# ScalarE's evacuations and gates four signs later, the first layer norm by halves, and block scaling on GpSimd in a transformer-like kernel

## The chip, the cores and the metric

One Trainium2 chip, of which the kernel uses one core. The metric is the device time of one execution in microseconds (us). All arithmetic is float32 except where named. The engines are called by the profile's names where rows are meant: PE (TensorE), DVE (VectorE), ACT (ScalarE), POOL (GpSimd), SP (SyncE, which issues the DMAs).

## The reference

The input x is 1024 tokens (2 sequences of 512) by 512 features. Four stages follow one another, each with a layer norm before it and a residual addition behind it:

```python
x = x + attention(layernorm(x))      # 32 heads of 16, 8 key/value heads, rope, softmax
x = x + ffn(layernorm(x))            # silu(x @ dq(w1).T) * (x @ dq(w2).T), then @ dq(w3).T; hidden width 1376
x = x + mamba_scan(layernorm(x))     # convolution, softplus, a scan over time with 1024 x 16 states
x = x + lora_experts(layernorm(x))   # base matmul plus top-2 of 16 rank-64 experts
```

dq is a quantize-dequantize of the weights done in the kernel: each block of 64 weights is divided by its largest absolute value, each quotient is replaced by the nearest of 16 code values, and the result is multiplied by the block maximum again.

## The kernel before, in words

Each engine has one hand-written instruction stream (`block.vector`, `block.scalar`, `block.tensor`, `block.gpsimd`, `block.sync`); they meet by counting semaphores. Within an engine everything runs in program order, so a waiting instruction holds back all that stands behind it.

**Start.** SP issues the constants, the first half of x (4 tiles of 128 tokens), the q/k/v weights, the bias, the second half of x, then the feed-forward weights (L391 to L407). DVE waits for the constants, sets up some buffers (L477 to L482), and runs `layernorm(0)`: statistics of both halves (L442), then `normalise` of all 8 tiles (L461). PE transposes the 8 tiles (L1209, two PSUM banks in turn), ACT copies each to XNT (`evac_ln`, L1005), and only then does PE start the q/k/v matmuls (L1222 to L1231). DVE adds bias and rotates each tile (`rope`, L485), with pieces of weight preparation between (L552 to L558).

**Feed-forward.** A *unit* is a piece of weights that goes through quantization: (W12, h) is the 128-row tile h of w1 and w2 together (h = 0 to 10), (W3, k) two 128-column tiles of w3. The nearest code is found as a sum over 15 code edges: ACT writes sign(weight - edge) into one of four MARK buffers (`mark`, L1064), DVE adds step x mark to an accumulator (`edge`, L620). `mark(t)` waits until `edge(t - 4)` has freed its buffer (L1071). Three units are done early, during attention, by ACT and POOL; the 14 units of `LATE` are done in 210 steps t, where `ORDER` interleaves two units, so that one unit ends every 15 steps. `scaled(h)` on DVE (L612) multiplies a tile by its reciprocal block maxima, which `prepare(h)` (L528) has computed; `mark` of the tile's first edge waits for it by `nf_v` (L1069). One step behind a unit's last edge (at `t == LAST[unit] + 1`, L707) DVE multiplies the codes by the block maxima (`scale_codes`, L642, or `w3_finish`, L662). PE then transposes the unit (`turn_w12`, L1322; `turn_w3`, L1334), ACT copies the transposed weights out of PSUM (`evac_w12`, L1101; `evac_w3`, L1119), PE computes gate and up projections of the two sequences b = 0, 1 (`gate_up`, L1361), ACT applies silu (L1111), and DVE multiplies (`hidden`, L674). PE's third matmul (`out_part`, L1346) is added to x by DVE (`out_tile`, L679).

Where these stand between the steps comes from `plan()` (L73), a small model of times that returns `AT`, a step number for each. DVE runs `hidden(h, b)` behind `edge(AT - 1)`; ACT ran `evac` behind `mark(AT)` and `silu` behind `mark(AT - 1)`. For tile h = 2, for example, the last edge is step 36, `scale_codes` follows edge 37, ACT's evacuation follows mark 40, its first silu follows mark 45 and its second mark 49; DVE's hidden steps follow edges 45 and 49. Every tile from h = 2 on has this pattern, 8 edges between `scale_codes` and the first hidden step and 4 between the two.

```python
if t >= NMARK:
    act.wait_ge(edge_done[ORDER[t - NMARK][0] % 2], 2 * (TURN[t - NMARK] + 1))   # L1070, in mark(t); NMARK = 4
if t == AT["evac", (m, k)] and m == W12:                                          # L1130
    evac_w12(k)
if t == AT["hidden", h, b] - 1:                                                   # L1140
    silu(h, b)
```

POOL does `rstd` (inverse square roots for the layer norms), the additions of the early units (`sums`, L902) and the splitting of q and k during attention; between `rstd(1)` and `rstd(2)` (L967 to L969) it has the last `sums` and nothing else.

Of the kernel before, what the change touches and what calls it, by code (L numbers as in the profile page):

```python
# [17 lines left out]
ALU = mybir.AluOpType  # L18
# [158 lines left out]
def build(nc, x, cst, wqkv, bqkv, w1, w2, w3, w_in, conv, wx, lnw, wdt, acol, w_out, base_w, base_b, lora_a, lora_b, out):  # L177
    ctx = ExitStack()
    with ctx:
# [210 lines left out]
        def _(sp):  # L390
            sp.dma_start(C, cst).then_inc(ld_const, 16)  # L391
            xv = x.rearrange("(i p) e -> p i e", p=P)
            sp.dma_start(X[:, 0:TS_, :], xv[:, 0:TS_, :]).then_inc(ld_x[0], 16)
            sp.dma_start(WQ, wqkv.rearrange("(c p) n -> p c n", p=P)).then_inc(ld_qkv, 16)
            sp.dma_start(BQ, bqkv.broadcast_to([P, 768])).then_inc(ld_qkv, 16)
# [43 lines left out]
        def _(dve):  # L439
# [30 lines left out]

            def layernorm(k):
                for half in range(2):
                    statistics(k, half)
                normalise(k)


            dve.wait_ge(ld_const, 16)  # L477
            V.tensor_copy(identb, ident).then_inc(init_done, 1)
            V.memset(V1, 0.0).then_inc(init_done, 1)
            dve.wait_ge(init_done, 2)  # L480
            V.memset(V1[:, :, :, HD:HD + 1], 1.0).then_inc(init_done, 1)
            V.memset(QT[KROWS:KROWS + 2, :, REP, :], 1.0).then_inc(init_done, 1)  # L482
            layernorm(0)

# [67 lines left out]
            for i in range(NT):  # L552
                rope(i)
                if i == 1:
                    prepare(0)
                    first_tile()
                if i >= 3:
                    w3_prepare(i - 3)  # L558
# [51 lines left out]
            dve.wait_ge(pv_done, NG * TS_)  # L610

            def scaled(h):  # L612

                n = ht_rows(h)
                b3 = WR[0:n, h % RING].rearrange("p w (b k) -> p (w b) k", k=BLK)
                dve.wait_ge(am_done, h + 1)
                V.tensor_tensor(b3, b3, AM[0:n, h % RING, 3].unsqueeze(2).broadcast_to([n, 2 * E // BLK, BLK]), ALU.mult)\
                 .then_inc(nf_v, 1)

# [65 lines left out]

            scaled(1)
            statistics(1, 1)
# [15 lines left out]
            for t in range(LATE_STEPS + 1):  # L703
                if t < LATE_STEPS:
                    edge(t)
                for unit in LATE:
                    if t == LAST[unit] + 1:  # L707
                        finish_unit(unit)
                for h in range(2, NH):
                    if t == max(0, FIRST[W12, h] - 8):  # L710
                        scaled(h)
                    if h >= 4 and t == FIRST[W12, h] - 12:
                        prepare(h)
                for h, b in itertools.product(range(NH), range(NB)):
                    if t + 1 == AT["hidden", h, b]:
                        hidden(h, b)
                for rng, j in itertools.product(range(NR), range(NT)):
                    if t + 1 == AT["out", rng, j]:
                        out_tile(rng, j)
# [170 lines left out]
        def _(pool):  # L890
# [76 lines left out]
            rstd(1)  # L967
            sums(s0, EARLY_STEPS)
            rstd(2)  # L969

# [31 lines left out]
        def _(act):  # L1002
            own = Steps(act, act_step)

            def evac_ln(k):  # L1005
                for i in range(NT):
                    act.wait_ge(ln_tr, NT * k + i + 1)
                    A.activation(XNT[:, :, i * P:i * P + P], bank(6 + i % 2).rearrange("p (c t) -> p c t", c=EC), ACT.Copy)\  # L1008
                     .then_inc(ln_ev, 1)

            evac_ln(0)
            act.wait_ge(init_done, 4)
            for i in range(NT):
                act.wait_ge(rope_read, i + 1)
                base = (i % 2) * 2 * BANK + QK
                A.activation(V1[:, i, :, 0:HD], psum[:, base:base + KV * HD].rearrange("p (k d) -> p k d", d=HD), ACT.Copy)\
                 .then_inc(v_done, 1)
# [107 lines left out]

            for t in range(2, max(AT.values()) + 1):
                if t < LATE_STEPS:
                    mark(t)
                for u, (m, k) in enumerate([(W12, 0)] + LATE):
                    if t == AT["evac", (m, k)] and m == W12:  # L1130
                        evac_w12(k)
                    if t == AT["evac", (m, k)] and m == W3:
                        for p in PAIRS[k]:
                            evac_w3(p)
                for h in range(NH):
                    if t == AT.get(("evac_early", h)):
                        for p in W3_EARLY_AFTER[h]:
                            evac_w3(p)
                    for b in range(NB):
                        if t == AT["hidden", h, b] - 1:  # L1140
                            silu(h, b)
# [66 lines left out]
        def _(pe):  # L1208
# [9 lines left out]
            pe.wait_ge(ld_const, 16)  # L1218
            transpose_ln(0)

            pe.wait_ge(ld_qkv, 32)
            for i in range(NT):  # L1222
# [4 lines left out]
                for a, n in ((0, BANK), (BANK, 768 - BANK)):  # L1227
                    o_ = psum[:, (i % 2) * 2 * BANK + a:(i % 2) * 2 * BANK + a + n]
                    for c in range(EC):
                        mm = T.matmul(o_, XNT[:, c, i * P:i * P + P], WQ[:, c, a:a + n], start=(c == 0), stop=(c == EC - 1))  # L1230
                mm.then_inc(qkv_done, 1)  # L1231

            used = {"mt": 0, "qt": 0, "et": 0}
# [315 lines left out]
```

## Time and profile before

| | us |
|---|---|
| median of 3 runs (1543.31 to 1546.68) | 1545.12 |
| the profiled execution | 1545.77 |
| its span | 1544.0 |
| busy in the span: PE, DVE, ACT, POOL | 1260.4, 1170.4, 754.3, 557.5 |

The profiled execution lies 0.65 above the median; the 1.8 between its time and its span lies around the span. The span divides into start and first layer norm with the q/k/v projections (0 to 77), attention (77 to 361), a second layer norm (361 to 376), the feed-forward stage (376 to 733), the scan stage (733 to 1366) and the last stage. Three lines of the page lead the chain that ended last: the scan's POOL multiplication L997 with 15% of the span, the gate and up matmuls L1372 with 11%, the scan stage's projection L1407 with 7%. The busy shares are means over stages with different limits and don't say what a change in one of them is worth.

### The profile page before, as it was taken

To read this page: it belongs to the slowest core of one execution; us is meant where nothing else is said; L and a number is where in the kernel's file an instruction comes from. 1 tells how busy PE (TensorE), PEld (TensorE's weight loads), DVE (VectorE), ACT (ScalarE), POOL (GpSimd) and SP (SyncE) were. 2 spreads that over 40 slices of the span, in tenths; PEclk is the share of its full clock that TensorE was granted. 3 is DMA by queue.
4 is the path that set the end of the run, shared out by engine and by line. 5 is a ranking of instruction groups with operands and counts; after the bars stand their busy time and mean duration, and the time that the engine had idled before them with its cause. 6 is when DMAs were issued, how large, how long until landed. Compare 5 with 4: busy or idle time off the path is not lost.

```text
span 1544.0 us, 13237 instructions
## 1 busy us (share of the span) xinstructions
PE 1260.4 (82%) x3960; PEld 519.7 (34%) x3960; DVE 1170.4 (76%) x1540; ACT 754.3 (49%) x926; POOL 557.5 (36%) x566
## 2 busy tenths in 40 slices
PE   5778888877568788797999778778778778788998
PEld 3433333323233333333444222222222222234644
DVE  5978888858988989876333599999999999933311
ACT  1148888887776878761211354444444444400100
POOL 0276665631000000000000057877877877820000
PEclk9959999999788899899999778998998998999799
DMA  6000000000000000003000000000010000020000
GB/s 238 1 1 2 1 2 1 2 2 14 14 27 14 14 11 0 1 1 123 0 0 0 0 1 0 1 0 1 0 55 0 1 0 1 0 93 0 1 28 27
DMA packets 16741, 26.21 MB, mean 17 GB/s; under 512 B 7488, under 2 KB 7744, under 8 KB 15904
## 3 DMA queue, kind: packets, MB, share of 16 engines
q1 hardware_dynamic: 16672, 25.37, 4.7%
q8 instruction: 33, 0.54, 0.1%
q14 instruction: 36, 0.29, 0.1%
HBM read 23.13 MB, written 2.10 MB: 16 GB/s over the span
## 4 chain that ended last, share of the span: by engine, by line
PE 44%; DVE 18%; POOL 15%; issue 15%; ACT 5%; DMA 1%; POOLq 0%; DVEq 0%; SPq 0%; ACTq 0%
POOL arena L997 15%; PE psum L1372 11%; PE psum L1407 7%; PE psum L1507 4%; DVE arena L789 3%; DVE arena L635 3%; DVE arena L566 3%; PE psum L1453 3%; PE psum L1258 3%; PE psum L1287 2%; PE psum L1468 2%; PE psum L1357 2%; PE psum L1276 2%; PE psum L1215 1%; PE psum L1230 1%
## 5 line engine op out<-in xcount | busy, mean ns | idle before, releaser
L1453 PE MATMUL psum<-arena 128*128 128x512 f32 x512 | 307.9, 685 | 93.6 <-POOL arena L997 93.2
L997 POOL TENSOR_TENSOR arena<-arena 128x512 f32<-128x512 f32 x256 | 328.9, 1290 | 87.3 <-DVE arena L789 86.9
L789 DVE TENSOR_TENSOR_SCAN arena<-psum,arena 128x512 f32<-128x512 f32 x256 | 310.2, 1212 | 0.0
L1189 ACT ACTIVATE psum<-arena 128x512 f32<-128x512 f32 x256 | 176.9, 692 | 248.2 <-DVE arena L789 224.1
L1073 ACT ACTIVATE arena<-arena 128x1024 f32<-128x1024 f32 (+2 forms) x210 | 216.7, 1101 | 11.1 <-DVE arena L635 7.4
L635 DVE SCALAR_TENSOR_TENSOR arena<-arena 128x1024 f32<-128x1024 f32 (+2 forms) x182 | 207.1, 1190 | 10.4 <-ACT arena L1073 9.1
L566 DVE TENSOR_REDUCE arena<-psum 128x1 f32<-128x512 f32 x256 | 169.8, 685 | 41.7 <-PE psum L1258 39.4
L1372 PE MATMUL psum<-arena 128*128 128x512 f32 (+1 forms) x352 | 172.9, 654 | 8.6 <-ACT arena L1108 8.6
L1453 PEld LDWEIGHTS psum<-arena 128*128 128x128 f32 x512 | 92.6, 208 | 250.9 <-POOL arena L997 225.4
L782 DVE TENSOR_TENSOR arena<-arena,psum 128x512 f32<-128x512 f32 x256 | 169.4, 662 | 5.2 <-PE psum L1446 4.7
L896 POOL TENSOR_TENSOR arena<-arena 128x4 f32<-128x4 f32 x8 | 9.1, 1143 | 454.7 <-DVE arena L458 454.7
L1024 ACT ACTIVATE arena<-psum 128x1024 f32<-128x1024 f32 x128 | 126.2, 1021 | 39.8 <-PE psum L1276 39.7
L913 POOL TENSOR_TENSOR arena<-arena 128x1024 f32<-128x1024 f32 x42 | 98.8, 2352 | 107.5 <-ACT arena L1061 107.5
L1258 PE MATMUL psum<-arena 96*128 96x512 bf16 x256 | 104.4, 415 | 14.2 <-DVE arena L566 13.6
L1407 PE MATMUL psum<-arena 128*128 128x512 f32 x256 | 111.1, 592 | 0.8 <-ACT arena L1008 0.8
L1372 PEld LDWEIGHTS psum<-arena 128*128 128x128 f32 (+1 forms) x352 | 72.4, 209 | 103.5 <-issue 91.4
L1446 PE MATMUL psum<-arena 80*128 80x512 bf16 x256 | 105.7, 415 | 1.7 <-issue 1.4
L1276 PE MATMUL psum<-arena 98*128 98x512 bf16 x256 | 78.1, 389 | 16.5 <-ACT arena L1024 15.6
L1357 PE MATMUL psum<-arena 128*128 128x512 f32 (+1 forms) x176 | 80.3, 607 | 5.0 <-DVE arena L684 3.5
L976 POOL TENSOR_TENSOR arena<-arena 128x512 f32<-128x512 f32 x16 | 20.3, 1266 | 174.9 <-DVE arena L774 174.9
L1008 ACT ACTIVATE arena<-psum 128x512 f32<-128x512 f32 x32 | 19.1, 597 | 111.8 <-PE psum L1215 111.3
L737 DVE TENSOR_SCALAR arena<-psum,arena 128x1024 f32<-128x1024 f32 x8 | 10.7, 1343 | 78.2 <-PE psum L1407 78.2
(153 smaller groups left out, 1502.3 us busy)
## 6 DMA issues: line engine op xcount, KB each, us to landing
arena<-w SPq DMA_DIRECT2D x20, 256.0 KB, 3.4
arena<-w_in SPq DMA_DIRECT2D x1, 4096.0 KB, 13.0
arena<-w SPq DMA_DIRECT2D x1, 2752.0 KB, 18.1
arena<-x SPq DMA_DIRECT2D x2, 1024.0 KB, 9.0
arena<-arena SPq DMA_DIRECT2D x128, 1.0 KB, 1.7
arena<-w_out SPq DMA_DIRECT2D x1, 2048.0 KB, 8.9
arena<-lora_b SPq DMA_DIRECT2D x1, 2048.0 KB, 9.5
out<-arena SPq DMA_DIRECT2D x8, 256.0 KB, 2.0
```

What stands on the lines that cost most here:

```text
L566: V.tensor_reduce(MX[:, g % 2, t, j:j + 1], bank(n % 2), AXX, ALU.max, negate=True).then_inc(max_read, 1)
L635: V.scalar_tensor_tensor(acc, mark, step, acc, ALU.mult, ALU.add).then_inc(done, 2)
L782: V.tensor_tensor(DB[m % 3], DU[:, m // NS % 2, :], bank(m % 3), ALU.mult).then_inc(dbu_done, 1)
L789: V.tensor_tensor_scan(HS[m % 4], bank(3 + m % 3), DB[m % 3], 0.0, ALU.mult, ALU.add)\
L997: G_.tensor_tensor(G[:, m % GN, :], HS[m % 4], CR[:, m % NS, b * S:b * S + S], ALU.mult).then_inc(g_done, 1)
L1024: A.activation(PR[:, step % 3, 2 * q:2 * q + 2, :], bank(2 + 2 * q, 2).rearrange("p (j t) -> p j t", j=2), ACT.Exp, scale=HD ** -0.5)\
L1073: A.activation(like(MARK[:, t % NMARK], unit), src, ACT.Sign, scale=float(SIGNS[i][0]), bias=const("edge_bias", src.shape[0])[:, i:i + 1]) ...
L1189: A.activation(bank(3 + m % 3), D[:, k % 2, :], ACT.Exp, scale=AC[:, NS * (k // NB) + n:NS * (k // NB) + n + 1])\
L1258: T.matmul(bank(n % 2), QT[0:KROWS, g % 4, j, t * P:t * P + P], QT[0:KROWS, g % 4, REP, :], start=True, stop=True).then_inc(max_ps, 1)
L1372: mm = T.matmul(bank(2 + 2 * w + b)[0:n], DQT[:, h % 2, w, c, 0:n], XNT[:, c, b * S:b * S + S], start=(c == 0), stop=(c == EC - 1))
L1407: mm = T.matmul(bank(2 * half + b), WI[:, e, half * DI + c * P:half * DI + c * P + P], XNT[:, e, b * S:b * S + S], start=(e == 0), stop=(e ...
L1453: T.matmul(bank(6 + k % 2), ident, G[:, m % GN, :], start=(n == 0), stop=(n == NS - 1)).then_inc(ysum, 1)
```

## The change

1. SP issues the first half of x ahead of the constants. DVE does its memsets and the statistics of the first half ahead of the wait for the constants, normalises tiles 0 to 3, then does the statistics of the second half, tiles 4 and 5, and tiles 6 and 7 behind rope(0) and rope(1). PE transposes tiles 0 to 3, starts the q/k/v matmuls, and transposes tiles 4 to 7 between them; ACT's evacuations of tiles 5 to 7 stand between its copies of v.
2. `scaled(h)` for h = 1 to 10 moves from DVE to POOL, behind `rstd(1)` and the last `sums`, in one row.
3. In ACT's stream `evac_w12`, `evac_w3` and `silu` stand four signs later than `AT` says (`+ NMARK`). DVE's and PE's streams keep their places.

```diff
@@ -388,9 +388,9 @@
 
         @block.sync
         def _(sp):
-            sp.dma_start(C, cst).then_inc(ld_const, 16)
             xv = x.rearrange("(i p) e -> p i e", p=P)
             sp.dma_start(X[:, 0:TS_, :], xv[:, 0:TS_, :]).then_inc(ld_x[0], 16)
+            sp.dma_start(C, cst).then_inc(ld_const, 16)
             sp.dma_start(WQ, wqkv.rearrange("(c p) n -> p c n", p=P)).then_inc(ld_qkv, 16)
             sp.dma_start(BQ, bqkv.broadcast_to([P, 768])).then_inc(ld_qkv, 16)
             sp.dma_start(X[:, TS_:NT, :], xv[:, TS_:NT, :]).then_inc(ld_x[1], 16)
@@ -468,19 +468,16 @@
                     V.tensor_scalar(XN[:, i % 2, :], X[:, i, :], MV[:, i, 0:1], RSTD[:, i:i + 1],
                                     ALU.subtract, ALU.mult).then_inc(ln_xn, 1)
 
-            def layernorm(k):
-                for half in range(2):
-                    statistics(k, half)
-                normalise(k)
-
-
+            V.memset(V1, 0.0).then_inc(init_done, 1)
+            dve.wait_ge(init_done, 1)
+            V.memset(V1[:, :, :, HD:HD + 1], 1.0).then_inc(init_done, 1)
+            V.memset(QT[KROWS:KROWS + 2, :, REP, :], 1.0).then_inc(init_done, 1)
+            statistics(0, 0)
             dve.wait_ge(ld_const, 16)
             V.tensor_copy(identb, ident).then_inc(init_done, 1)
-            V.memset(V1, 0.0).then_inc(init_done, 1)
-            dve.wait_ge(init_done, 2)
-            V.memset(V1[:, :, :, HD:HD + 1], 1.0).then_inc(init_done, 1)
-            V.memset(QT[KROWS:KROWS + 2, :, REP, :], 1.0).then_inc(init_done, 1)
-            layernorm(0)
+            normalise(0, range(TS_))
+            statistics(0, 1)
+            normalise(0, (TS_, TS_ + 1))
 
             def rope(i):
                 base = (i % 2) * 2 * BANK
@@ -551,6 +548,8 @@
 
             for i in range(NT):
                 rope(i)
+                if i < 2:
+                    normalise(0, (TS_ + 2 + i,))
                 if i == 1:
                     prepare(0)
                     first_tile()
@@ -608,14 +607,6 @@
 
             dve.wait_ge(et_tr, NG)
             dve.wait_ge(pv_done, NG * TS_)
-
-            def scaled(h):
-
-                n = ht_rows(h)
-                b3 = WR[0:n, h % RING].rearrange("p w (b k) -> p (w b) k", k=BLK)
-                dve.wait_ge(am_done, h + 1)
-                V.tensor_tensor(b3, b3, AM[0:n, h % RING, 3].unsqueeze(2).broadcast_to([n, 2 * E // BLK, BLK]), ALU.mult)\
-                 .then_inc(nf_v, 1)
 
             def edge(t):
 
@@ -683,7 +674,6 @@
                     dve.wait_ge(x_ffn, n - NT + 1)
                 V.tensor_tensor(X[:, i, :], X[:, i, :], bank(6 + n % 2), ALU.add).then_inc(x_ffn, 1)
 
-            scaled(1)
             statistics(1, 1)
             dve.wait_ge(e_add, EDGES_N - 1)
             scale_codes(0, codes((W12, 0)))
@@ -707,8 +697,6 @@
                     if t == LAST[unit] + 1:
                         finish_unit(unit)
                 for h in range(2, NH):
-                    if t == max(0, FIRST[W12, h] - 8):
-                        scaled(h)
                     if h >= 4 and t == FIRST[W12, h] - 12:
                         prepare(h)
                 for h, b in itertools.product(range(NH), range(NB)):
@@ -966,6 +954,16 @@
             s0 = early(SLOT(NG, TS_))
             rstd(1)
             sums(s0, EARLY_STEPS)
+            def scaled(h):
+
+                n = ht_rows(h)
+                b3 = WR[0:n, h % RING].rearrange("p w (b k) -> p (w b) k", k=BLK)
+                pool.wait_ge(am_done, h + 1)
+                G_.tensor_tensor(b3, b3, AM[0:n, h % RING, 3].unsqueeze(2).broadcast_to([n, 2 * E // BLK, BLK]), ALU.mult)\
+                 .then_inc(nf_v, 1)
+
+            for h in range(1, NH):
+                scaled(h)
             rstd(2)
 
             def times_u(k):
@@ -1002,15 +1000,17 @@
         def _(act):
             own = Steps(act, act_step)
 
-            def evac_ln(k):
-                for i in range(NT):
+            def evac_ln(k, tiles=range(NT)):
+                for i in tiles:
                     act.wait_ge(ln_tr, NT * k + i + 1)
                     A.activation(XNT[:, :, i * P:i * P + P], bank(6 + i % 2).rearrange("p (c t) -> p c t", c=EC), ACT.Copy)\
                      .then_inc(ln_ev, 1)
 
-            evac_ln(0)
+            evac_ln(0, range(TS_ + 1))
             act.wait_ge(init_done, 4)
             for i in range(NT):
+                if i < TS_ - 1:
+                    evac_ln(0, (TS_ + 1 + i,))
                 act.wait_ge(rope_read, i + 1)
                 base = (i % 2) * 2 * BANK + QK
                 A.activation(V1[:, i, :, 0:HD], psum[:, base:base + KV * HD].rearrange("p (k d) -> p k d", d=HD), ACT.Copy)\
@@ -1123,21 +1123,21 @@
                 A.activation(DQ3[0:m, p, :].rearrange("p (j q r) -> p j r q", j=2, r=2),
                              bank(p % 2)[0:m].rearrange("p (j r q) -> p j r q", j=2, r=2), ACT.Copy).then_inc(w3_ev, 1)
 
-            for t in range(2, max(AT.values()) + 1):
+            for t in range(2, max(AT.values()) + NMARK + 1):
                 if t < LATE_STEPS:
                     mark(t)
                 for u, (m, k) in enumerate([(W12, 0)] + LATE):
-                    if t == AT["evac", (m, k)] and m == W12:
+                    if t == AT["evac", (m, k)] + NMARK and m == W12:
                         evac_w12(k)
-                    if t == AT["evac", (m, k)] and m == W3:
+                    if t == AT["evac", (m, k)] + NMARK and m == W3:
                         for p in PAIRS[k]:
                             evac_w3(p)
                 for h in range(NH):
-                    if t == AT.get(("evac_early", h)):
+                    if t == AT.get(("evac_early", h), -NMARK) + NMARK:
                         for p in W3_EARLY_AFTER[h]:
                             evac_w3(p)
                     for b in range(NB):
-                        if t == AT["hidden", h, b] - 1:
+                        if t == AT["hidden", h, b] + NMARK - 1:
                             silu(h, b)
 
             evac_ln(2)
@@ -1216,8 +1216,7 @@
                     mm.then_inc(ln_tr, 1)
 
             pe.wait_ge(ld_const, 16)
-            transpose_ln(0)
-
+            transpose_ln(0, range(TS_))
             pe.wait_ge(ld_qkv, 32)
             for i in range(NT):
                 pe.wait_ge(ln_ev, i + 1)
@@ -1229,6 +1228,8 @@
                     for c in range(EC):
                         mm = T.matmul(o_, XNT[:, c, i * P:i * P + P], WQ[:, c, a:a + n], start=(c == 0), stop=(c == EC - 1))
                 mm.then_inc(qkv_done, 1)
+                if i < TS_:
+                    transpose_ln(0, (TS_ + i,))
 
             used = {"mt": 0, "qt": 0, "et": 0}
 
```

## Rows read from the trace of the kernel before

**Rows 1.** The chain that ended last from 376 to 700, shares by line.
```profile
by line: PE psum L1372 53.4%; DVE arena L635 15.1%; issue 9.5%; ACT arena L1073 5.4%; PE psum L1331 5.0%; ACT arena L1108 2.1%; DVE arena L651 2.1%; DVE arena L684 1.8%; ACT arena L1117 1.1%; PE psum L1357 1.1%; ACT arena L1123 0.9%; PE psu
```
**Rows 2.** Busy time in a stretch: PE, PEld, DVE, ACT, POOL, then granted clock, DMA.
```profile
376.00:700.00 324.00, 249.15 (x589) 113.33 (x589) 283.21 (x311) 238.97 (x256) 0.00 (x0) 0.87 0.03 10
```
**Rows 3.** Timeline of DVE, one tile (h = 2): start, duration, what, [idle before].
```profile
433.09 1.29 DVE L651 TENSOR_TENSOR arena<-arena 128x512 f32<-128x512 f32 x2
434.51 0.69 DVE L632 TENSOR_SCALAR arena<-arena 128x1024 f32<-128x1024 f32 x1
435.12 8.21 DVE L635 SCALAR_TENSOR_TENSOR arena<-arena 128x1024 f32<-128x1024 f32 x7
445.70 0.69 DVE L677 TENSOR_TENSOR arena<-arena,psum 128x512 f32<-128x512 f32 x1 [2.38 <-ACT arena L1117]
446.79 4.63 DVE L635 SCALAR_TENSOR_TENSOR arena<-arena 128x1024 f32<-128x1024 f32 x4 [0.40 <-ACT arena L1073]
452.57 0.69 DVE L677 TENSOR_TENSOR arena<-arena,psum 128x512 f32<-128x512 f32 x1 [1.14 <-ACT arena L1117]
453.66 3.50 DVE L635 SCALAR_TENSOR_TENSOR arena<-arena 128x1024 f32<-128x1024 f32 x3 [0.40 <-ACT arena L1073]
```
**Rows 4.** Timeline of ACT, the same tile.
```profile
434.98 0.60 ACT L1108 ACTIVATE arena<-psum 128x512 f32<-128x512 f32 x1
436.33 5.29 ACT L1073 ACTIVATE arena<-arena 128x1024 f32<-128x1024 f32 x5
445.07 0.60 ACT L1117 ACTIVATE arena<-psum 128x512 f32<-128x512 f32 x1 [3.45 <-PE psum L1372]
```
**Rows 5.** Timeline of PE: gate and up matmuls of tiles 0, 2 and 3.
```profile
376.91 14.00 PE L1372 MATMUL psum<-arena 128*128 128x512 f32 x32 [1.82 <-ACT arena L1108]
...
436.49 15.42 PE L1372 MATMUL psum<-arena 128*128 128x512 f32 x32 [0.69 <-ACT arena L1108]
...
460.47 17.07 PE L1372 MATMUL psum<-arena 128*128 128x512 f32 x32 [0.69 <-ACT arena L1108]
```
**Rows 6.** Waits of DVE from 376 to 700: total us, times, longest.
```profile
DVE arena L677 <- ACT arena L1117: 27.8, 18, 3.8
DVE arena L635 <- ACT arena L1073: 9.1, 21, 0.8
```
**Rows 7.** Timeline of the start, several engines.
```profile
7.94 2.47 DVE L453 BATCH_NORM_STATS2 arena<-arena 128x6 f32<-128x512 f32 x4
...
15.17 2.47 DVE L453 BATCH_NORM_STATS2 arena<-arena 128x6 f32<-128x512 f32 x4 [4.28 <-DMA arena<-x]
...
18.21 1.24 POOL L896 TENSOR_TENSOR arena<-arena 128x4 f32<-128x4 f32 x1 [6.15 <-DVE arena L458]
...
25.18 36.28 PE L1230 MATMUL psum<-arena 128*128 128x512 f32 x112
...
46.03 0.97 DVE L490 TENSOR_TENSOR psum<-psum,arena 128x768 f32<-128x768 f32 x1 [0.28 <-PE psum L1230]
```
**Rows 8.** Timeline of ACT between attention and feed-forward.
```profile
363.12 2.19 ACT L1073 ACTIVATE arena<-arena 128x1024 f32<-128x1024 f32 x2 [3.37 <-DVE arena L617]
...
370.74 4.11 ACT L1008 ACTIVATE arena<-psum 128x512 f32<-128x512 f32 x6 [0.42 <-PE psum L1215]
```
**Rows 9.** Timeline of ACT and of DVE at the unit (W3, 3).
```profile
605.70 1.23 ACT L1123 ACTIVATE arena<-psum 128x512 f32<-128x512 f32 x2 [0.33 <-PE psum L1342]
...
612.61 0.68 DVE L684 TENSOR_TENSOR arena<-arena,psum 128x512 f32<-128x512 f32 x1
```
**Rows 10.** Groups of DVE from 376 to 700: the multiplications that move to POOL.
```profile
L617 DVE TENSOR_TENSOR arena<-arena 128x1024 f32<-128x1024 f32 (+1 forms) x9 | 10.9, 1216 | 0.0
```
**Rows 11.** POOL's and DVE's timeline, and line L591 (ns min/median/max).
```profile
333.72 2.35 POOL L913 TENSOR_TENSOR arena<-arena 128x1024 f32<-128x1024 f32 x1 [5.05 <-ACT arena L1061]
...
334.50 1.85 DVE L591 TENSOR_TENSOR arena<-arena 128x256 f32<-128x256 f32 x1
...
L591 DVE TENSOR_TENSOR arena<-arena x16: 424/1301/1853, 142.1 to 361.5; 128x256 f32<-128x256 f32 x16
```

## The prediction

> **What bounds the kernel now.** I read the chain that ended last for the feed-forward stretch first. It is led by the gate and up matmuls, L1372, with 53%; DVE's edge additions L635 have 15% [rows 1]. That surprises beside the busy times, where DVE leads with 283.21 of 324 and PE has 249.15 [rows 2]. So I followed one tile on three engines. DVE ends the tile's `scale_codes` at 434.38 (433.09 + 1.29), works through 8 edges until 443.33 (435.12 + 8.21), and then stands still for 2.38 until the silu is there [rows 3]. ACT made that silu at 445.07, after 3.45 idle for PE [rows 4]; PE had begun the gate and up matmuls at 436.49, released by ACT's evacuation [rows 5]. The second hidden step waits 1.14 in the same way [rows 3]. So each tile is a loop: scale_codes, transposes, ACT's evacuation, half a gate_up, silu, hidden, the second half, hidden, 3 edges, scale_codes of the next unit. PE's part of it sets the time, DVE waits 27.8 in it for silus [rows 6]. What must be watched is the time from scale_codes to PE's start: 434.38 to 436.49.
>
> At the start, PE begins q/k/v only at 25.18, after all 8 tiles are transposed, and DVE's rope(3) at 46.03 is the last that waits for PE [rows 7]; behind it DVE bounds until attention.
>
> The sum is made against the profiled execution, 1545.77, which is 0.65 above the median of the runs. A measurement of this kernel can tell about 0.2% from no change.
>
> **The evacuation four signs later.** Before, the evacuation of tile 2 stands behind mark 40, which waits for edge 36, an edge ahead of scale_codes; it ran at 434.98, at once [rows 4]. Now it stands behind mark 44, and mark 44 waits for edge 40, the third edge behind scale_codes. The first three edges there end at 434.51 + 0.61 + 2 x 1.14 + about 0.1 = 437.5 (0.61 is the start-to-start distance to 435.12, and 1.14 the pitch of the 7 that take 8.21) [rows 3]. Mark 44 then takes one sign, 1.06 (5.29 / 5) [rows 4], so the evacuation starts at 438.6 instead of 434.98. Its two halves now find both transposes ready and run without the short wait between them, so PE starts at about 439.7 instead of 436.49: **+3.2 a tile**. The edges on DVE give no cover, since DVE already waits at the end of this path. Ten tiles (h = 1 to 10) have it: 32.0; the last has short steps behind its scale_codes, where I take 2.5 for 3.2. Together **+31.3**. The bounds are 2.5 and 3.6 a tile, with and without the gap between the halves: 25 to 36.
>
> The silus four signs later cost nothing more: the silu of hidden step 46 stands behind mark 49, which waits for edge 45, and that is over at 443.33; plus one sign that is 444.4, still ahead of PE (445.07, and now 448.3). If PE were early instead, each of the 22 hidden steps would wait a sign and a silu, 1.06 + 0.60 [rows 4]. What is gained: ACT no longer stands at a silu while DVE eats up its signs, so the waits of edges for signs, 9.1 in 21 [rows 6], go. About 3 of them lie between scale_codes and the second hidden step, where PE's path sets the time and gives nothing back. **-6.2** (bounds 0 and -9.1).
>
> **TensorE's clock.** PE's 32 passes of a gate_up took 14.00 where PE had worked right before and 15.42 or 17.07 behind an idle stretch [rows 5]; the difference is time at the lower of its two levels (granted 0.87 over the stretch [rows 2]). PE now stands idle 3.2 longer between transposes and gate_up, so the range stays 15.42 to 17.07, its middle 16.25. Before, the ten tiles had 158.9 in all, of which the rows show the shortest and the longest. 162.5 - 158.9 gives **+3.6** (bounds 0 and 12).
>
> **The entry to the feed-forward.** `scaled(1)` on DVE released ACT's mark(0) at 363.12 [rows 8]. On POOL it stands behind rstd(1), whose second half needs the statistics of the second half of x; these come 1.2 earlier since DVE no longer scales [rows 10], at about 365, rstd adds 1.2 [rows 7], and then comes the scaling of 128x1024. POOL took 2.35 for an operation of that shape [rows 11]. So mark(0) goes to about 369.3, and behind it in ACT's queue stand mark(1) and the 8 evacuations of the layer norm, whose last one ended at 374.85 [rows 8]; they end near 377.5 to 378. PE's transposes and DVE's normalisations are queued behind these evacuations, and w3_finish_early behind those; edge(0) then comes at about 379. The evacuation of tile 0 stood behind mark(2) and now stands behind mark(6), which needs edge(2), about 382.1; plus a sign, plus two copies: PE starts at 384.4 instead of 376.91 [rows 5], +7.5. It then starts at the lower clock level, not at 14.00 but near 15.6: +1.6. The scaling of tile 3, which DVE had before the first late finish, is saved, -1.1 (that of tile 2 lies ahead of a wait). **+8.0** (bounds 3 and 10).
>
> **Scaling on POOL otherwise.** DVE loses 9 multiplications of 1.22 in the stretch [rows 10]. Six (h = 4, 5, 6, 8, 9 and 2) lie ahead of a first hidden step that waits for PE: saved time becomes waiting time, 0. Tile 3 is counted. There is a price, too: an addition of two SBUF tiles on DVE, L591, takes 0.42 alone, and at 334.50 took 1.85 and ended with POOL's operation of 333.72 to 336.07 [rows 11]: DVE stood blocked by POOL. The edges are such operations. So each POOL scaling holds DVE for up to 2.35. Behind prepare(h) of a W12 tile that falls into the 3 to 5 that DVE waits anyway. At the unit (W3, 2) DVE bounds: up to +2.35 against -1.22, I take **+1.0** (bounds -1.2 and 2.4). The Trainium skill has this as a rule (SBUF — State Buffer, section SBUF: two separate sides): the port pair of the two is an exclusive lock for the whole instruction, also for a DVE operation with two SBUF inputs. By that rule alone, with nothing else on the path, the part of POOL would be a loss. The row agrees.
>
> **(W3, 3).** Its evacuation, before at 605.70, is also late by 3.8. The first output part of the second range needs it, and DVE took that part at 612.61 with no wait [rows 9]. PE starts it at 610.8, 3.4 plus the slower clock at first: 616. DVE is then 3.4 late, gets 1.2 back from the missing scaling and loses 0.5 to PE again: **+2.9** (bounds 0 and 4). (W3, 2) and (W3, 4) have the late evacuation too, but what follows on PE there needs only earlier tiles: 0.
>
> **x by halves.** The second half of x lands at 15.17 as before, since its place in SP's queue stays [rows 7]. Tiles 0 to 3 are ready long before: statistics ran at 7.94 behind memsets [rows 7] and now run near 5.5, so q/k/v of tile 0 starts near 13.5, when its weights are in. Tile 4 is normalised behind 15.17 + 2.9 + 1.24 (POOL) [rows 7], about 20.0; PE transposes it (0.7) and goes on with q/k/v of tile 1 at 20.7. Before, four q/k/v tiles took 25.35 to 46.0, 5.16 each. Now tile 3 ends at 20.7 + 3 x 5.16 + 2 x 0.6 = 37.4. rope(3) is 8.5 earlier, and all behind it runs as before: **-8.5** (bounds -6 and -10). Nothing in attention waits for a fixed time, so the gain is carried on.
>
> **Sum.** -8.5 + 31.3 - 6.2 + 3.6 + 8.0 + 1.0 + 2.9 = +32.1. On 1545.77 that is 1577.9, against the median 1577.2: **1577**.
>
> **Rivals.**
> *Faster: DVE is the bound, not PE's path.* If the edges filled DVE, so that the hidden steps had slack of more than the 3.2, the late evacuation would be hidden, and what counts is that DVE loses 9 multiplications (-11) and 9.1 of sign waits, with -8.5 at the start: -28.6, 1517. It decides at the first hidden step of a tile: slack above 3.2. For it speaks DVE's busy time [rows 2]; against it, that this step had no slack but a wait, 2.38 here and 27.8 in all [rows 3, 6]. 8%.
> *Blocked by POOL in full.* If POOL's scalings hold DVE for 2.35 on the path each time, 10 x 2.35 come on top: 1601. For it speaks L591 [rows 11], against it that six of them fall into waits. 6%.
> *The loss is small.* ACT's lead in signs may be worth more than I give, or the entry costs nothing; with the low end of each term +5 to +15, 1550 to 1560. 6%.
> *x by halves brings nothing*, if the matmuls of tile 0 wait for the weights or PE's interleaving stalls: 1586, inside the range.
>
> **Numbers.** My own forecast has 80%. Its terms' bounds add to about +17 and +50; I take 1562 to 1592, which leaves out most of the 8%, of the 6% above and of the 6% below. Faster 0.08, within 0.2% 0.02, slower 0.90.
>
> **What would show it.** In the changed profile the evacuation L1108's new line should begin about 4.2 behind scale_codes, not 0.6; DVE's wait for silu should grow from 27.8 to about 60; its waits for signs should be near 0; PE should idle about 4 between a tile's transposes and gate_up; DVE's rope(3) should start near 37.5; the stretch from the first gate_up to the scan stage should be 30 to 40 longer. A wait for silu that does not grow, or an evacuation right behind the transposes, would prove me wrong.

## The result and the profile after

The changed kernel takes 1580.55 us (median of 4, 1579.81 to 1581.52) against 1544.47 for the kernel before: ratio 1.0232, 95% interval 1.0214 to 1.0250, **slower by 36**. The profiled execution took 1580.62, its span 1578.8: 34.8 more than before.

Tile 2 shows the loss; every row is start, duration, what, and in brackets the engine's idle time before it with what ended that. First DVE's timeline, then ACT's, in the changed kernel (L642 is scale_codes, L623 and L626 the edges, L668 the hidden steps; on ACT L1108 is the evacuation, L1117 the silu, L1073 the signs):

```profile
436.93 1.28 DVE L642 TENSOR_TENSOR arena<-arena 128x512 f32<-128x512 f32 x2
438.35 0.69 DVE L623 TENSOR_SCALAR arena<-arena 128x1024 f32<-128x1024 f32 x1
438.96 8.02 DVE L626 SCALAR_TENSOR_TENSOR arena<-arena 128x1024 f32<-128x1024 f32 x7
453.00 0.69 DVE L668 TENSOR_TENSOR arena<-arena,psum 128x512 f32<-128x512 f32 x1 [6.01 <-ACT arena L1117]
453.60 4.62 DVE L626 SCALAR_TENSOR_TENSOR arena<-arena 128x1024 f32<-128x1024 f32 x4
459.92 0.69 DVE L668 TENSOR_TENSOR arena<-arena,psum 128x512 f32<-128x512 f32 x1 [1.70 <-ACT arena L1117]
460.53 3.49 DVE L626 SCALAR_TENSOR_TENSOR arena<-arena 128x1024 f32<-128x1024 f32 x3
```
```profile
436.84 5.66 ACT L1073 ACTIVATE arena<-arena 128x1024 f32<-128x1024 f32 x5
442.40 1.06 ACT L1108 ACTIVATE arena<-psum 128x512 f32<-128x512 f32 x2
443.36 5.30 ACT L1073 ACTIVATE arena<-arena 128x1024 f32<-128x1024 f32 x5
452.37 0.60 ACT L1117 ACTIVATE arena<-psum 128x512 f32<-128x512 f32 x1 [3.71 <-PE psum L1373]
```

scale_codes ends at 438.21 and the evacuation begins at 442.40, 4.2 behind it; before it was 0.6 [rows 3, 4]. DVE's wait at the first hidden step grows from 2.38 to 6.01, and the 0.40 for a sign is gone. PE's timeline (L1332 the transposes, L1373 gate and up) shows the hole that this leaves, 3.88 before the matmuls against 0.69 [rows 5]:

```profile
437.67 1.97 PE L1332 MATMUL psum<-arena 128*128 128x128 f32 x8 [4.66 <-DVE arena L642]
443.52 15.68 PE L1373 MATMUL psum<-arena 128*128 128x512 f32 x32 [3.88 <-ACT arena L1108]
```

DVE's waits from 370 to 735 (total, times, longest), to set beside [rows 6]; no edge waits for a sign any more:

```profile
DVE arena L668 <- ACT arena L1117: 72.8, 22, 7.6
DVE arena L675 <- PE psum L1358: 4.3, 3, 3.4
```

Where the 34.8 came up, read at the starts of the finishing steps of the units (scale_codes, w3_finish) and at the end of attention in both traces:

| stretch | before | after | difference |
|---|---|---|---|
| start to the last attention tiles (DVE at 348.91 / 343.86) | 348.91 | 343.86 | -5.05 |
| from there to the finish of tile 1 (407.21 / 410.11) | 58.30 | 66.25 | +7.95 |
| ten units behind tiles 1 to 10, from finish to next finish | 244.76 | 273.46 | +28.70 |
| units behind (W3, 2) and (W3, 3) | 46.65 | 49.30 | +2.65 |
| finish of (W3, 4), 698.62 / 732.87, to the end | 845.4 | 845.9 | +0.6 |

The first row holds chance too: the same point of attention lies between 347.07 and 349.26 in the seven traces without the halves of x, and between 342.10 and 344.32 in six with them. The other rows don't depend on it.

The ten units took 25.88, 23.98, 25.64, 24.77, 25.16, 24.15, 24.05, 24.66, 23.92 and 22.55 before, and 26.82, 27.00, 27.21, 27.26, 28.35, 27.71, 27.50, 27.95, 27.57 and 26.09 after.

### The profile page after: what moved, and what is told of

The parts are those of the page before. It is cut to its first block, busy times and chain, and to the rows that moved or that the text cites. A ratio compares the mean times of both kernels' runs of the same rounds, so it can differ in the third digit from the quotient of the medians.

```text
span 1578.8 us, 13237 instructions
## 1 busy us (share of the span) xinstructions
PE 1265.8 (80%) x3960; PEld 523.3 (33%) x3960; DVE 1171.7 (74%) x1530; ACT 762.9 (48%) x926; POOL 582.1 (37%) x576
## 4 chain that ended last, share of the span: by engine, by line
PE 42%; DVE 18%; POOL 15%; issue 15%; ACT 9%; SPq 1%; DMA 1%; POOLq 0%; DVEq 0%; ACTq 0%
POOL arena L995 15%; PE psum L1373 8%; PE psum L1408 7%; ACT arena L1073 4%; PE psum L1454 4%; PE psum L1508 3%; DVE arena L626 3%; DVE arena L565 3%; PE psum L1358 3%; DVE arena L777 3%; PE psum L1259 2%; PE psum L1288 2%; PE psum L1469 2%; PE psum L1229 2%; PE psum L1277 1%
## 5 line engine op out<-in xcount | busy, mean ns | idle before, releaser
L1073 ACT ACTIVATE arena<-arena 128x1024 f32<-128x1024 f32 (+2 forms) x210 | 227.4, 1108 | 90.0 <-DVE arena L626 68.7
L626 DVE SCALAR_TENSOR_TENSOR arena<-arena 128x1024 f32<-128x1024 f32 (+2 forms) x182 | 215.7, 1241 | 0.0
L1373 PE MATMUL psum<-arena 128*128 128x512 f32 (+1 forms) x352 | 175.1, 661 | 47.1 <-ACT arena L1108 47.1
L1373 PEld LDWEIGHTS psum<-arena 128*128 128x128 f32 (+1 forms) x352 | 73.2, 212 | 143.4 <-issue 92.8
L962 POOL TENSOR_TENSOR arena<-arena 128x1024 f32<-128x1024 f32 (+1 forms) x10 | 25.4, 2546 | 248.5 <-DVE arena L539 248.5
L1259 PE MATMUL psum<-arena 96*128 96x512 bf16 x256 | 104.2, 414 | 14.2 <-DVE arena L565 13.5
L1358 PE MATMUL psum<-arena 128*128 128x512 f32 (+1 forms) x176 | 82.0, 618 | 8.7 <-issue 5.4
```

The costliest lines, as they stand in the source:

```text
L626: V.scalar_tensor_tensor(acc, mark, step, acc, ALU.mult, ALU.add).then_inc(done, 2)
L1073: A.activation(like(MARK[:, t % NMARK], unit), src, ACT.Sign, scale=float(SIGNS[i][0]), bias=const("edge_bias", src.shape[0])[:, i:i + 1]) ...
L1259: T.matmul(bank(n % 2), QT[0:KROWS, g % 4, j, t * P:t * P + P], QT[0:KROWS, g % 4, REP, :], start=True, stop=True).then_inc(max_ps, 1)
L1358: mm = T.matmul(bank(6 + k % 2), HT[0:n, h, i * P:i * P + P], DQ3[0:n, h, :], start=(h == lo), stop=(h == hi - 1))
L1373: mm = T.matmul(bank(2 + 2 * w + b)[0:n], DQT[:, h % 2, w, c, 0:n], XNT[:, c, b * S:b * S + S], start=(c == 0), stop=(c == EC - 1))
```

## The experiments

Twelve further kernels were measured, in four groups, each beside the kernel before (medians 1544.70, 1543.57, 1544.63 and 1543.85). Ratios and differences are to the kernel before of the same group, except where another kernel is named.

**Three parts alone, and both kinds of late step together.** `x_halves_only` has part 1 of the change, `scaling_on_pool_only` part 2, `late_signs_only` part 3, `no_late_signs` parts 1 and 2.

x_halves_only: 

> The kernel before with only the layer norm by halves and x ahead of the constants. The trace of the changed kernel has rope(3) 5.6 and the end of attention 5.05 earlier than before: 1539 to 1540. My first working (8.5): 1536. Rival (the gain is lost again at a later stage): 1544.

Measured: 1539.68 against 1544.70, ratio 0.9967 (0.9955 to 0.9979). The halves are worth 5.0, as the traces said, not the 8.5 that I had predicted.

scaling_on_pool_only: 

> The kernel before with only the scaling moved to POOL. My theory: mark(0) and with it the layer norm's evacuations come some 5 later, PE's first gate_up about 3 later, tile 3's scaling saves 1.2, the others fall into waits or are given back by edges blocked for 1.7 each: +1 to +4, 1546 to 1549. Rival one (DVE is the bound): -8 to -11, 1534 to 1537. Rival two (each POOL operation blocks DVE on the path): +15, 1560.

Measured: 1547.08, ratio 1.0015 (1.0006 to 1.0024): +2.4, within my theory, against both rivals. Taking the multiplications off DVE brought nothing: the ten units behind tiles 1 to 10 took 245.1 against 244.8. ACT's first two signs began at 366.70, before at 363.12 [rows 8], and the first gate_up at 378.27, before at 376.91 [rows 5]; as attention ended 1.8 earlier in this execution, they are 5.4 and 3.2 later, the 5 and 3 that I had expected.

no_late_signs: 

> The changed kernel with ACT's evacuations and silus back at their old places; x by halves and the scaling on POOL stay. My theory: -5 from the halves, +1 to +4 from POOL: 1541 to 1544. Rival (DVE-bound, the scaling gains 10): 1530.

Measured: 1541.55 against 1543.57, ratio 0.9981 (0.9972 to 0.9990). As expected; the two parts about add up.

late_signs_only: 

> The kernel before with both the evacuations and the silus four signs later, nothing else. My theory: nearly all of the loss is here. The parts add up to the change, so 1580.5 + 5 from the halves that are missing, minus 1 to 4 for the scaling back on DVE: 1582 to 1585. Rival (POOL's blocking makes a good part of the loss): under 1575.

Measured: 1585.72, ratio 1.0270 (1.0255 to 1.0286): +42.2. The whole loss is here, more than the change loses in all. The three parts alone add to 42.2 - 5.0 + 2.4 = 39.6, the change has 36.1; the difference of 3.5 is no more than the four 95% intervals leave open (half widths of 2.4, 1.9, 1.4 and 2.8), so nothing is shown to lie between the parts.

**Which late step?**

```diff
-                    if t == AT["evac", (m, k)] and m == W12:
+                    if t == AT["evac", (m, k)] + 4 and m == W12:      (evac_late_only; likewise w3)
-                        if t == AT["hidden", h, b] - 1:
+                        if t == AT["hidden", h, b] + 3:                (silu_late_only)
```

evac_late_only: 

> The kernel before with only ACT's evacuations (of w1/w2 tiles and of w3) four signs later; silus, x and the scaling as before. My theory (the late evacuation lengthens the path scale_codes to gate_up by 3.2 for each of ten tiles, about 5 at tile 0 plus the slower clock, 3 at the unit (W3, 3)): 1580 to 1588, and an evacuation 4.2 behind scale_codes. Rival (the silus four signs later cost the time, each hidden step waiting for a sign and a silu): about as before, 1545 to 1550.

Measured: 1595.04, ratio 1.0328 (1.0312 to 1.0344): +50.3. The direction is as I said, the size is above my range. Its DVE rows in the trace show both costs at once, the long wait for the silu and, unlike in the changed kernel, the waits for signs:

```profile
458.62 0.69 DVE L677 TENSOR_TENSOR arena<-arena,psum 128x512 f32<-128x512 f32 x1 [8.12 <-ACT arena L1117]
459.71 4.63 DVE L635 SCALAR_TENSOR_TENSOR arena<-arena 128x1024 f32<-128x1024 f32 x4 [0.40 <-ACT arena L1073]
465.48 0.69 DVE L677 TENSOR_TENSOR arena<-arena,psum 128x512 f32<-128x512 f32 x1 [1.14 <-ACT arena L1117]
466.57 3.50 DVE L635 SCALAR_TENSOR_TENSOR arena<-arena 128x1024 f32<-128x1024 f32 x3 [0.40 <-ACT arena L1073]
```

At this tile the evacuation began 5.5 behind the end of scale_codes (441.62, then 447.08), not 4.2: ACT was behind with its signs, because it had stood at the silu for PE, and had to make five in a row (5.29) before it could evacuate. With the silus late as well, in late_signs_only, the evacuation of this tile begins 4.2 behind, and the two together cost 8 less than the evacuations alone.

silu_late_only: 

> The kernel before with only ACT's silus four signs later. My theory: hidden steps that wait for PE anyway don't notice, the waits of edges for signs (9.1 in all) go, the few hidden steps with no slack (tiles 1, 3, 4, 6, 7) lose up to 1.7 each: 1540 to 1549. Rival (silus are what costs): 22 x 1.7 on the path, about 1580.

Measured: 1555.14, ratio 1.0066 (1.0053 to 1.0080): +10.4, a miss above my 1540 to 1549, though far from the rival's 1580. About half of it is made by the order of the steps in this experiment. The evacuation of the early w3 tiles kept its old place, step 35, and so came ahead of the late second silu of tile 1. ACT:

```profile
430.76 1.12 ACT L1123 ACTIVATE arena<-psum 128x512 f32<-128x512 f32 x2 [2.82 <-PE psum L1342]
431.76 3.21 ACT L1073 ACTIVATE arena<-arena 128x1024 f32<-128x1024 f32 x3
434.87 0.59 ACT L1117 ACTIVATE arena<-psum 128x512 f32<-128x512 f32 x1
```

It waits for transposes that PE makes only behind all of gate_up, and DVE's hidden step waited 5.33 behind it. The stretch that holds tile 1 took 28.28 against 25.88 before; in evac_one_silu_four below, where the early evacuations move along with the silus, it took 24.54, and the whole kernel 5.4 less. The other half belongs to the silus. At tile 0 DVE's first hidden step, which waited for nothing before, waited 3.12 for a silu that stood behind signs, and that stretch took 45.18 against 41.35; I had not listed tile 0. Of the tiles that I had listed as without slack, 6 and 7 lost 1.15 and 1.08, while 3 and 4 lost nothing (-0.93, +0.11).

**How many signs?** If the reason is the edge for which the sign ahead of the evacuation waits, the loss must not grow evenly: the first sign costs nothing.

```diff
-                    if t == AT["evac", (m, k)] + NMARK and m == W12:
+                    if t == AT["evac", (m, k)] + 1 and m == W12:       (or + 2; likewise w3; silus stay + NMARK)
```

evac_one_silu_four: 

> As late_signs_only (1585.7), with the evacuations one sign later instead of four; silus (and the evacuations of the early w3 tiles, which must not pass them) four later. My theory: mark 41 waits for edge 37, which is over ahead of scale_codes, so nothing is late: 10 x 3.2, 2.9 at (W3, 3) and 6 at tile 0 come back, 1543 to 1549. Rival (the loss grows evenly with the number of signs): a quarter of the loss of evacuations stays, about 1555.

evac_two_silu_four: 

> As before, with the evacuations two signs later. My theory: mark 42 waits for edge 38, the short first edge behind scale_codes (0.7), so the evacuation is 1.35 late and PE's start 0.95: about 10 for the ten tiles, 1 at (W3, 3), 3 to 4 at tile 0: 1556 to 1562. Rival (evenly): about 1565.

Measured: 1549.73 (ratio 1.0039, 1.0025 to 1.0052) and 1561.05 (1.0108, 1.0092 to 1.0123); with four, in late_signs_only, it is 1585.72. So four signs lose 36.0 against one, and of these the step from one to two loses 11.3, the two steps from two to four 24.7. The first was 0.7 over my range, the second in it. The whole times alone would hardly decide against the rival, since the steps behind the first sign are nearly even (11.3, then 12.3 each). What decides is the price of the first sign, read where late silus stand on both sides: the nine units behind tiles 2 to 10 took 220.1 in silu_late_only with the evacuations in their old places, and 221.0, 230.3 and 246.9 with one, two and four signs, so +0.8, +9.4 and +16.5. The one-sign kernel still loses 5.1 against the kernel before. Its profiled execution has +2.9 in the entry, up to the finish of tile 1, where silu_late_only has +3.8, so most of this belongs to the late silus.

PE's start of gate_up at tile 2 stood 3.40 behind the start of scale_codes before; with one sign it is 3.39, with two 4.33 (I had worked out 0.95 more), with four 6.60. In the first the evacuation of tile 2 runs in two halves behind PE's transposes as before; in the second it begins at 437.21, 1.9 behind the end of scale_codes (434.00 + 1.28), where I had worked out 1.95:

```profile
435.40 0.59 ACT L1108 ACTIVATE arena<-psum 128x512 f32<-128x512 f32 x1
436.17 0.60 ACT L1108 ACTIVATE arena<-psum 128x512 f32<-128x512 f32 x1 [0.18 <-PE psum L1331]
```
```profile
433.91 3.39 ACT L1073 ACTIVATE arena<-arena 128x1024 f32<-128x1024 f32 x3
437.21 1.06 ACT L1108 ACTIVATE arena<-psum 128x512 f32<-128x512 f32 x2
```

**A faster version.** If PE's path sets the hidden steps and DVE stands before them, DVE should do edges there. These kernels have x by halves, scaling on DVE and evacuations in their old places.

```diff
-                    if t + 1 == AT["hidden", h, b]:
+                    if t + 1 == AT["hidden", h, b] + 2:                (+ 2, + 2, + 3 on DVE)
-                        if t == AT["hidden", h, b] - 1:
+                        if t == AT["hidden", h, b] + 2 - 1:            (+ 2, + 3, + 4 on ACT)
```

hidden_two_later: 

> A version meant to be faster: x by halves, scaling on DVE, evacuations in their old places, DVE's hidden steps two edges later and ACT's silus two signs later with them, so that DVE works through two edges where it stood waiting for the silu. My theory (PE's path sets the hidden steps, DVE waits 27.8 there before): 12 to 18 of these waits go, 1521 to 1528. Rival (another part of the loop takes the time, such as the waits for signs): 1535 to 1540, no better than x by halves.

hidden_two_silu_three: 

> As hidden_two_later, with the silus three signs later instead of two, so that ACT has one sign more in hand when it stops for PE. My theory: the 0.4 that an edge waits for its sign behind each hidden step go as well, 4 to 8 less than hidden_two_later: 1515 to 1522. Rival (a silu behind one more sign comes too late for DVE): slower than hidden_two_later.

hidden_three_silu_four: 

> As hidden_two_silu_three (1526.0), with the hidden steps three edges later and the silus four signs later. What DVE still waits for silus there is 10.8; my theory: up to 5 of that go at the tiles that still wait, but the output parts behind the second hidden step come closer to the next evacuation: 1522 to 1528. Rival (hidden steps now come too late, and PE waits for them): 1530 or more.

Measured: 1528.48 (ratio 0.9896, 0.9881 to 0.9911), 1526.03 (0.9883, 0.9868 to 0.9898) and, in the third group, 1520.91 (0.9845, 0.9831 to 0.9858). The first gained 11.2 against x_halves_only and lies 0.5 above my range; the second gained 2.5 more, in direction as I said, but is 4 above my range; the third came out 1.1 below the range, faster than I gave it. The gain lies where it should: the ten units took 242.7 in x_halves_only and 234.1, 229.9 and 226.1 in these three. The waits of the third from 376 to 690 show that the silus are now in time, and what has come in their place, output parts of PE and a few signs:

```profile
DVE arena L683 <- PE psum L1359: 25.4, 11, 6.2
DVE arena L634 <- ACT arena L1074: 4.3, 3, 2.3
DVE arena L676 <- ACT arena L1118: 0.3, 1, 0.3
```

**The lost part of the start.** The last kernel swaps two ACT steps in that version.

```diff
             for i in range(NT):
-                if i < TS_ - 1:
-                    evac_ln(0, (TS_ + 1 + i,))
                 act.wait_ge(rope_read, i + 1)
 ...
                  .then_inc(v_done, 1)
+                if i < TS_ - 1:
+                    evac_ln(0, (TS_ + 1 + i,))
```

v_copy_first: 

> hidden_three_silu_four (1520.9) with ACT's copy of v ahead of the evacuation of the late layer norm tile in each of the three turns, instead of behind it. My theory of what the first part lacked of my 8.5 (5.6 at rope(3)): PE waits about 1.0 at three q/k/v tiles for a v copy that is queued behind an evacuation whose transpose PE has only just made. Then rope(3) starts 2 to 3 earlier, near 38, and the time is 1517.5 to 1519.5. Rival (rope or the late second half of x holds PE there in any case): rope(3) at 40.4 as now, 1521.

Measured: rope(3) at 37.17, 2.7 earlier than the 39.89 of hidden_three_silu_four, which differs in nothing else. The three waits of PE for copies of v, about 1.0 each, are gone. The time is 1519.63 (1517.78 to 1526.13; one of its executions was 6 above the others), ratio 0.9858 (0.9836 to 0.9881) against 0.9845: no measurable gain. The profiled executions of the two differ by 3.7 in span, but they are the fastest of the four here and the slowest of the five there. So the step at the start is shown and its worth at the end is not.

## Why the prediction was right

I had said 1577 in a range of 1562 to 1592; it is 1580.55. The main mechanism, the late evacuation, was right in cause and close in size; two of the smaller terms were wrong in size, by 3.5 and 3.7, and fell against each other, which was luck. Point by point:

- **The evacuation four signs later** (+31.3): shown, by the parts alone and by the steps of one, two and four. PE's start behind the start of scale_codes moved at tile 2 from 3.40 to 6.59, the 3.2 that I worked out; so at tiles 1, 3, 4 and 8. At tiles 6, 7 and 9 it moved by 3.9, since there the transposes had run faster before (2.68), at tile 5 by 3.6 and at tile 10 by 2.9. Over the ten tiles these differences sum to 34.2, 2.9 more than the term. The prediction had read tile 2 and taken the others for alike.
- **Waits for signs** (-6.2): gone, all 9.1. From the second hidden step to the next finish the ten units took 48.3 before and 43.0 after, so 5.4 came back there, all of it at tiles 1 to 9. Another 1.2 of these waits stood behind tile 0's second hidden step and came back in the entry, below.
- **The clock** (+3.6): wrong for the ten tiles. Their gate_ups took 158.0 in all, 158.9 before. Longer idling did not lengthen them. At tile 2 the granted clock over gate_up was 0.91 before and 0.89 after, 15.42 and 15.68. The term held for tile 0 alone, and there by more: 17.07 at a granted 0.82 against 14.00 at 1.00, where I took 15.6.
- These three terms sum to 28.7 in the prediction and 28.70 in the traces. That is chance in part: the traces have 34.2 up to PE's start, -0.1 from there to the second hidden step and -5.4 behind it, against my 31.3, +3.6 and -6.2.
- **The entry** (+8.0): 7.95 in the table, of other parts than mine. In the changed kernel PE started gate_up at 379.27; with the 5.05 of the start that is 7.4 later, for which I had 7.5. From there to the second hidden step it took 3.1 longer, for which I had the 1.6 of the clock. From that step to the finish of tile 1 it took 2.5 less: the 1.1 of the scaling that I had, and 1.2 of waits for signs that I had counted elsewhere. One sum of the prediction is off on the way: 365, rstd and the scaling give 368.6 for mark(0) and not 369.3; it began at 363.49, which with the 5.05 is 368.5.
- **Scaling on POOL** (+1.0 at the unit (W3, 2)): -0.2. DVE lost 1.1 there (three edges took 4.59 where they take 3.49 without POOL) and saved the 1.2 of its own scaling. The lock is there, but costs less than the bound. DVE's edges, then POOL, at tile 3 of the changed kernel:

```profile
471.20 6.27 DVE L626 SCALAR_TENSOR_TENSOR arena<-arena 128x1024 f32<-128x1024 f32 x4
480.15 0.69 DVE L668 TENSOR_TENSOR arena<-arena,psum 128x512 f32<-128x512 f32 x1 [2.67 <-ACT arena L1117]
```
```profile
471.36 2.76 POOL L962 TENSOR_TENSOR arena<-arena 128x1024 f32<-128x1024 f32 x1 [51.07 <-DVE arena L539]
```

  Four edges took 6.27 where four without POOL take 4.62: DVE lost 1.65 while POOL's operation took 2.76. It is one edge that lost it: the first took 1.16, the second, begun at 472.3, took 2.92, the others 1.21. The Trainium skill's rule (SBUF — State Buffer, section SBUF: two separate sides) that the one which comes first holds the port pair fits: DVE's edge began at 471.20, ahead of POOL; POOL's row would then hold a wait for this edge, and the second edge's a wait for POOL until 474.12. Behind the edges DVE still waited 2.67 for the silu, so the 1.65 cost nothing, as I had said.
  The prediction had left out where POOL holds DVE longest. Its first three scalings run beside the layer norm's normalisations:

```profile
361.16 7.12 DVE L468 TENSOR_SCALAR arena<-arena 128x512 f32<-128x512 f32 x5
```
```profile
361.49 6.06 POOL L962 TENSOR_TENSOR arena<-arena 128x1024 f32<-128x1024 f32 x3
```

  The first and the last of these five took 0.54, the three between them 2.12 each, so DVE lost 4.7. POOL's three took 1.97 to 2.08, less than any of the later ones beside edges (2.76). PE waited 0.87 and 0.49 for two of the normalisations; how much of that reached the first gate_up was not separated from the late mark(0).
- **(W3, 3)** (+2.9): +2.87. DVE waited 3.35 for the first output part.
- **x by halves** (-8.5): -5.05, the term that I had mis-sized. rope(3) ran at 40.41 instead of near 37.5. Two things were missing. q/k/v of tile 0 began at 14.79 instead of 13.5, so that tile 1 began at 21.41 instead of 20.7. And PE waited about 1.0 for ACT's copy of v ahead of three q/k/v tiles, two of which (2 and 3) lie ahead of rope(3). On ACT that copy stands behind the evacuation of a late layer norm tile, whose transpose PE makes only behind the q/k/v tile before. PE, then ACT:

```profile
33.42 0.60 PE L1215 MATMUL psum<-arena 128*128 128x128 f32 x4
34.97 5.40 PE L1229 MATMUL psum<-arena 128*128 128x512 f32 x16 [0.94 <-ACT arena L1016]
```
```profile
34.06 0.60 ACT L1006 ACTIVATE arena<-psum 128x512 f32<-128x512 f32 x1 [6.02 <-PE psum L1215]
34.55 0.27 ACT L1016 ACTIVATE arena<-psum 128x128 f32<-128x128 f32 x1
```

  I had counted the transposes put between PE's matmuls, and not what the evacuations put between ACT's copies would hold up. v_copy_first showed it: without these waits rope(3) is 2.7 earlier.
- **The range.** The bounds of the terms add to +8 and +58, not to about +17 and +50 as the prediction has it. The measured time lies near the middle of the stated range, so the range was not put to the test. Of the signs that I had named, DVE's wait for silus is 72.8 and not about 60.

Of the rivals, "DVE is the bound" fell with scaling_on_pool_only, which gained nothing, and with hidden_two_later, which gained by giving DVE work where it waited. "Blocked by POOL in full" fell with the +2.4. "The loss is small" and "x by halves brings nothing" fell with +42.2 for the late steps and -5.0 for the halves.

## What to carry to other kernels

A step moved later in one engine's queue is as late as the last thing for which the steps now ahead of it wait. Look that up by name (mark 44 waits for edge 40) before asking how long those steps take; here the first position was free, and the next three moved PE's start by 3.2, about an edge each. The busiest engine need not be the bound: here the loop ran through a chain of other engines while DVE had the most busy time; look at where it waits, and move its own steps later there rather than the steps that it waits for. When steps are put between others on one queue, follow each new neighbour on every engine.

## What the hardware showed that I had not expected

Giving PE 2.9 to 3.9 more idle time ahead of gate_up did not make gate_up longer (158.0 against 158.9 over ten tiles); at tile 2 the granted clock over it was 0.91 before and 0.89 after. A GpSimd multiplication beside DVE's edges took 2.76, where beside the normalisations it took 1.97 to 2.08, and one edge lost 1.7; the normalisations lost 1.6 each. So at the normalisations the loss fell on DVE, and beside the edges POOL's operation was longer as well.
